# The scan's stationary matrix and the context's rest tile widened from 64 to 128 columns

## The chip, the cores and the metric

The kernel runs on one core of a Trainium2 chip. The metric is the device time of one launch in microseconds (us). Two kinds of time appear below: the times of timed runs, and the span of one execution that the hardware profiler recorded, from its first instruction to its last.

## The reference

Two attention layers share a context of 154 rows per batch. Layer 0 ends with a linear recurrence over the sequence, whose states are what the change is about:

```python
x = residual + _mha(layernorm(x), layernorm(ctx), W_qkv, ...)     # layer 0, 8 heads
U = (layernorm(x) @ W_in.T + b_in) @ Bmat                          # (2, 2048, 64)
def step(s, u_t):
    s = silu(s @ A.T) + u_t                                        # 64 states
    return (s, s)
_, states = lax.scan(step, zeros, U)                               # 2048 steps
x = x + states @ Cmat + mod
...
k = (ctx @ Wk + bk); v = (ctx @ Wv + bv)                           # layer 1, 16 heads of 64
scores = where(mask == 0, -inf, q k^T / 8); out = softmax(scores) v @ Wo + bo + x
return layernorm(out) * gamma + beta
```

## The kernel before, in words

The program has four parts one after the other, with a barrier between them: the preparation of layer 0 (`prepare_layer0`), layer 0 over 16 blocks of 256 tokens (`run_layer` with layer 0), the part between the layers (`scan_and_prepare_layer1`), and layer 1 over 16 blocks (`run_layer` with layer 1). In the two layers the order of each engine's work is written out by a list of due times; the change leaves that list alone.

The part between the layers does two things at once. The first is the recurrence. The 2048 steps are cut into 128 chunks of 16 steps, all chunks advance together, and two rounds of 16 steps (32 scan steps) bring the states to where they no longer change. One scan step is one product on TensorE and one SiLU on ScalarE. The product (line 772) has `aa` as its stationary matrix, which is A stored so that 128 rows (64 states `h`, 64 inputs `u`) go in and 64 rows come out, and 256 moving columns (2 batches of 128 chunks). The SiLU (line 831) reads the bank `Z` and writes the states into `hu`; the next scan step on TensorE waits for it (semaphore `h_ready`), and the SiLU waits for the product (`z_ready`).

The second is layer 1's keys and values from the context. Between two scan steps TensorE does some "pieces" of these products, in the order of the list `jobs`: after each of the scan steps 0 to 15 two pieces of the keys (line 791: stationary a 128x128 piece of `Wk`, moving the 320 context columns `ct`), and after each of the steps 16 to 31 one piece of the values (line 795: stationary a piece of the context, moving 512 columns of `Wv`). The values come in groups: group 2 is the rest of the context, the 26 rows of each batch that are left after 128, padded to 32 each, so 64 columns (`cT_rest`); groups 0 and 1 are the 128 full rows of each batch. The order is 2, 0, 1 for the first half of the value heads and again 2, 0, 1 for the second, four pieces each. Steps 16 to 19 thus carry rest pieces, steps 20 to 27 pieces of the full rows, steps 28 to 31 rest pieces of the second half; what is left of the second half runs after the scan.

All these products are float32, and each shows as two loads and two matmuls in the profile.

VectorE keeps the low parts of keys and values, splits the weights `Wq` and `Wo` (one transfer each into one `staging` buffer; the transfer of `Wo` waits until `Wq` is split), and after the last scan step tests whether the states have settled (lines 924 to 933) before it keeps the last three value jobs. Its order is fixed: keys 0 to 3, the split of `Wq`, keys 4 to 7, the first values job (the rest), the split of `Wo`, the next two values jobs, the test and the remaining values.

The helpers that the change touches: `evacuate_context` copies the transposed context from PSUM to `ct` and `ct_rest` on ScalarE, and the job "aa" of `prepare_layer0` copies the transposed A to `keep["aa"]` on ScalarE.

Of the kernel before, what the change touches and what calls it, by code (L numbers as in the profile page):

```python
# [14 lines left out]
F32 = mybir.dt.float32  # L15
F32R = mybir.dt.float32r
I32 = mybir.dt.int32
ALU = mybir.AluOpType
ACT = mybir.ActivationFunctionType
AX_X = mybir.AxisListType.X  # L20

P = 128
D = 512
KC = D // P
BATCH, SEQ = 2, 2048
# [5 lines left out]
KEYS = 154  # L31
MAIN = P
REM = KEYS - MAIN
GAP = 32
SECOND = MAIN + GAP
CW = 2 * SECOND
# [8 lines left out]
STATE = 64  # L45
EPS = 1e-5
SCALE = 1.0 / 8.0
MASKED = 3.0e38
NO_KEY = 2.0e38
CHUNK = 16  # L50
CHUNKS = SEQ // CHUNK
# [141 lines left out]
def build(nc, a, y_dram):  # L193
    scratch = nc.dram_tensor("x1_dram", (TOKENS, D), F32, kind="Internal").ap()
    with ExitStack() as ctx:
        sb, sem = makers(nc, ctx)
        keep = dict(
            ident=sb("ident", [P, P], F32),

            hu=sb("hu", [P, BATCH, CHUNK, 1 + CHUNKS], F32),  # L200
            aa=sb("aa", [P, STATE], F32),
            cc=sb("cc", [P, D], F32),


            room_in=sem("room_in"),
            cx_padded=sem("cx_padded"),
            cx_in=sem("cx_in"),
            bank=[ctx.enter_context(nc.psum_tensor(f"bank{i}", [P, 512], F32)) for i in range(8)],
        )
        with ExitStack() as c1:  # L210
            with ExitStack() as cr:
                keep["room"] = cr.enter_context(nc.sbuf_tensor("room", [P, 2, KC * 2 * D], F32, side="right"))
                with ExitStack() as c0:
                    sb0, _ = makers(nc, c0)
                    l0 = attention_tensors(sb0, "0", KC)
                    l0 |= dict(
                        wu=[sb0(f"wu_{x}", [P, KC, P], F32R) for x in ("high", "low")],
                        ubias=sb0("ubias", [P, 1], F32),
                        mod=sb0("mod", [P, BATCH, D], F32),
                        fresh=sb0("fresh", [P, TILES, D], F32),  # L220
                    )
                    with ExitStack() as cp:
                        prepare_layer0(nc, cp, sem, a, keep, l0, in_turns(a["x"]))
                    keep["cx"] = cr.enter_context(nc.sbuf_tensor("cx1", [P, 3, D], F32, side="right"))
                    keep["bk"] = cr.enter_context(nc.sbuf_tensor("bk_col", [P, 2 * KC], F32, side="right"))
                    with ExitStack() as cw:
                        run_layer(nc, cw, sem, 0, keep, l0, in_turns(a["x"]), in_tiles(scratch),
                                  [a[w].rearrange("(k p) n -> p k n", p=P) for w in ("Wk", "Wv")], early=a)
                sb1, _ = makers(nc, c1)
                l1 = attention_tensors(sb1, "1", 2 * KC)  # L230
                l1 |= dict(
                    kbd_dram=nc.dram_tensor("kbd1_dram", (P, 2 * KC, 2, 2, KEYS // 2), F32, kind="Internal").ap(),
                    mask=sb1("mask", [P, BATCH, KEYS], F32),
                    gamma=sb1("gamma", [P, D], F32),
                    beta=sb1("beta", [P, D], F32),
                )
                with ExitStack() as cs:
                    scan_and_prepare_layer1(nc, cs, sem, a, keep, l1)
            with ExitStack() as cw:  # L239
                run_layer(nc, cw, sem, 1, keep, l1, in_tiles(scratch), in_turns(y_dram), gain=(a["gamma"], a["beta"]))  # L240
# [59 lines left out]
def evacuate_context(nc, bank, ct, rest, group):  # L300

    if group < BATCH:
        return nc.scalar.activation(ct[:, :, SECOND * group:SECOND * group + MAIN], bank[:].rearrange("p (k c) -> p k c", k=KC), ACT.Copy)
    x = bank[:, 0:KC * 2 * GAP].rearrange("p (k c) -> p k c", k=KC)
    for b in range(BATCH):
        nc.scalar.activation(ct[:, :, SECOND * b + MAIN:SECOND * (b + 1)], x[:, :, GAP * b:GAP * (b + 1)], ACT.Copy)
    return nc.scalar.activation(rest[:], x, ACT.Copy)


def context_tile(ct, rest, group, k):  # L310
# [31 lines left out]
def prepare_layer0(nc, ctx, sem, a, keep, l0, x_tile):  # L342

    sb, _ = makers(nc, ctx)
    bank, ident = keep["bank"], keep["ident"]
# [13 lines left out]
    rest = sb("values_rest", [P, D], F32R)  # L359
    ct, ct_rest = sb("cnT", [P, KC, CW], F32), sb("cnT_rest", [P, KC, 2 * GAP], F32)  # L360
# [71 lines left out]
    @block.scalar  # L432
    def _(act):
        column = lambda x: x.rearrange("(c p) -> p c", p=P)
        for e in range(2):
            act.dma_start(a2[:, STATE * e:STATE * (e + 1)], a["A"]).then_inc(prog_in, 16)
        act.dma_start(pp[:], a["pp"][:, 0:MAIN, :].rearrange("b p n -> p b n")).then_inc(prog_in, 16)
        act.dma_start(wp[:], a["W_prog"].rearrange("(c p) n -> p c n", p=P)).then_inc(prog_in, 16)
        act.wait_ge(padded, 2)
        act.dma_start(ppr[0:REM, :, :], a["pp"][:, MAIN:KEYS, :].rearrange("b p n -> p b n")).then_inc(prog_in, 16)  # L440
        act.dma_start(g1c[:], column(a["g1"]), allow_slow_non_contiguous=True).then_inc(col_in, 16)
        act.dma_start(b1c[:], column(a["beta1"]), allow_slow_non_contiguous=True).then_inc(col_in, 16)
        act.dma_start(bqk[:], column(a["b_qkv"][0:2 * D]), allow_slow_non_contiguous=True).then_inc(col_in, 16)

        def with_affine(dst, src, k):
            return nc.scalar.activation(dst, src, ACT.Identity, bias=b1c[:, k:k + 1], scale=g1c[:, k:k + 1])

        for n, (kind, i) in enumerate(jobs):
            if (kind, i) in by_dve:
                continue  # L450
            act.wait_ge(filled, n + 1)
            x = bank[n % 8]
            if kind == "ctxT":
                act.wait_ge(col_in, 16 * 3)
                for k in range(KC):
                    last = with_affine(ct[:, k, 0:MAIN], x[:, P * k:P * k + P], k)
            elif kind == "wT":
                m, r = divmod(i, KC)
                last = nc.scalar.activation(wt[:, m, :, P * r:P * r + P], by_chunk(x), ACT.Copy)
            elif kind == "keys":  # L460
                if i == 0:
                    act.wait_ge(zeroed, 1)
                for e in range(2):
                    rows = slice(HD * e, HD * e + HD)
                    last = keys_high(nc, by_batch(x[rows, :]), bqk[rows, KC + i:KC + i + 1], head_keys(l0, i, e, 0, slice(0, BATCH)))
            elif kind == "aa":
                last = nc.scalar.activation(keep["aa"][:], x[:, 0:STATE], ACT.Copy)
            elif kind == "wprogT":
                last = nc.scalar.activation(wpt[:], x[0:64, :], ACT.Copy)
            elif kind == "mean":  # L470
                last = nc.scalar.activation(mean[:], x[0:64, 0:BATCH], ACT.Copy, scale=1.0 / KEYS)
            elif kind == "wu":
                last = nc.scalar.activation(wur[:], by_chunk(x), ACT.Copy)
            elif kind == "ubias":
                last = nc.scalar.activation(l0["ubias"][:], x[:, 0:1], ACT.Copy)
            elif kind == "mod":
                last = nc.scalar.activation(l0["mod"][:, i, :], x[:], ACT.Copy)
            last.then_inc(drained, 1)
# [198 lines left out]
def scan_and_prepare_layer1(nc, ctx, sem, a, keep, l1):  # L677
# [4 lines left out]
    sb, _ = makers(nc, ctx)  # L682
    bank, ident, hu, aa = keep["bank"], keep["ident"], keep["hu"], keep["aa"]
# [6 lines left out]
    sto, stq = staging[:].rearrange("p (k n) -> p k n", n=D), staging[:].rearrange("p (k n) -> p k n", n=W)  # L690
    late = stk.rearrange("p (s a) (u x) -> p u s a x", a=2, x=P)[:, :, :, :, 0:KEYS // 2]
    k_dram = l1["kbd_dram"]
    ct, ct_rest = sb("cT", [P, KC, CW], F32), sb("cT_rest", [P, KC, 2 * GAP], F32)
    rest = sb("values_rest1", [P, D], F32R)

    bv = [l1["gamma"], l1["beta"]]
    ones = sb("ones1", [P, 1], F32)
    mask_in = sb("mask_int", [P, BATCH, KEYS], I32)
    ends = sb("ends", [STATE, BATCH, CHUNKS], F32)
    diff, limit, good = sb("diff", [STATE, BATCH, CHUNKS], F32), sb("limit", [STATE, 1], F32), sb("good", [STATE, 1], F32)  # L700
    flag = sb("unsettled", [1, 1], I32)
# [16 lines left out]
    Z, GOODS, FIRST_BANK = 0, 1, 2  # L718
# [49 lines left out]
    def _(pe):  # L768
        def scan_step(moving, s):

            pe.wait_ge(h_ready, s + 1)
            nc.tensor.matmul(bank[Z][0:STATE, 0:BATCH * CHUNKS].rearrange("p (b c) -> p b c", b=BATCH), aa[:], moving,
                             start=True, stop=True).then_inc(z_ready, 1)

        def before(t):
# [90 lines left out]
    def _(dve):  # L866
# [43 lines left out]
        nc.vector.tensor_copy(ends[:], state(CHUNK - 1)).then_inc(ends_kept, 1)  # L910
        dve.wait_ge(small_in, SMALL)
        step.then(nc.vector.tensor_scalar(l1["nbq"][:], l1["nbq"][:], -SCALE, None, ALU.mult))
        nc.vector.tensor_scalar(l1["mask"][:], mask_in[:], 0, MASKED, ALU.is_equal, ALU.mult)
        dve.wait_ge(bv_in, 16 * 2)
        dve.wait_ge(zeroed, 5)
        keep_values(FIRST_VALUES)
# [421 lines left out]
```

## Time and the profile before

| what | value |
|---|---|
| timed runs before | 1278.38, 1279.38, 1279.41 us, median 1279.38 |
| the profiled execution, whole time | 1277.37 us |
| its span | 1275.6 us |
| mean granted TensorE clock | 0.986 of full speed |
| TensorE busy with matmuls | 1219.0 us, 96% of the span |
| the part between the layers, first to last instruction | 471.17 to 541.38 us of the span |

The engines are written PE (TensorE's matmuls), PEld (its weight loads, which overlap the matmuls), DVE (VectorE), ACT (ScalarE), POOL (GpSimd) and SPq (the DMA issues of SyncE). An operation such as `128*64 128x256` on PE is a product with a stationary tile of 128 rows and 64 columns, whose moving operand gives 256 columns. A note in square brackets is the idle time of the engine before that row and what ended it; "issue" means that the profile shows nothing that the engine waited for. PEclk is the clock that TensorE was granted, 1.00 being 2.4 GHz and 0.50 being 1.2 GHz.

### The profile page before, as it was taken

How to read it: one execution, taken by the hardware profiler on the slowest of the kernel's cores; microseconds unless marked ns; L12 is line 12 of the kernel's file. 1: busy time of each engine (PE TensorE's matmuls, PEld its weight loads, DVE VectorE, ACT ScalarE, POOL GpSimd, SP SyncE). 2: the span in 40 equal slices, each digit the busy share in tenths (PEclk: the TensorE clock that was granted, in tenths of full speed). 3: DMA queues.
4: the chain of work that ended last, by engine and by line, in shares of the span. 5: the costliest groups of instructions: out<-in, count | busy, mean ns of one | idle time of the engine just before them, and what ended most of it. 6: DMA issues, size and time to landing. Idle time of an engine off the chain costs nothing.

```text
span 1275.6 us, 27587 instructions
## 1 busy us (share of the span) xinstructions
PE 1219.0 (96%) x8323; PEld 1088.9 (85%) x8323; DVE 875.9 (69%) x2868; ACT 727.4 (57%) x2515; POOL 756.2 (59%) x1437
## 2 busy tenths in 40 slices
PE   3989999999999959899999999999999999999996
PEld 2689999999999944389999999999999999999995
DVE  3768777777777624866776676777677677767764
ACT  1366666666666624166665655666566566656662
POOL 5257878878877750034645655664665566466556
PEclk8989999999999989999999999999999999999999
DMA  8034222222121122320001100101110010011000
GB/s 229 34 123 147 68 67 68 60 69 72 52 75 59 51 102 87 46 67 1 20 16 34 35 10 26 35 21 40 49 34 10 26 34 16 20 34 34 10 9 34
DMA packets 44846, 64.56 MB, mean 51 GB/s; under 512 B 14773, under 2 KB 17077, under 8 KB 44701
## 3 DMA queue, kind: packets, MB, share of 16 engines
q1 hardware_dynamic: 41580, 62.56, 15.9%
q8 instruction: 69, 1.13, 0.4%
q10 hardware_dynamic: 3121, 0.25, 0.2%
q14 instruction: 76, 0.62, 0.2%
HBM read 44.76 MB, written 18.04 MB: 49 GB/s over the span
## 4 chain that ended last, share of the span: by engine, by line
PE 56%; POOL 0%; DVE 0%; ACT 0%; DMA 0%; POOLq 0%; issue 0%
PE bank L188 15%; PE bank L190 15%; PE bank L189 15%; PE bank L1084 7%; PE bank L1052 2%; PE bank L1095 1%; PE bank L1094 1%; PE bank L1045 1%; DMA ring_l<-x_dram 0%; DVE ring_l L1232 0%; DVE xT_low_l L1189 0%; POOLq L239 0%; ACT L1157 0%; POOL ring_l L1301 0%; POOL ring_l L1305 0%
## 5 line engine op out<-in xcount | busy, mean ns | idle before, releaser
L1276 POOL TENSOR_TENSOR normed_l<-probs_l,inv_l 128x256 f32<-128x256 f32 x384 | 235.4, 613 | 352.3 <-DVE inv_l L1216 346.5
L1157 ACT ACTIVATE probs_l<-bank,least_l 128x154 f32<-128x154 f32 x768 | 291.1, 390 | 6.9 <-DVE least_l L1204 3.6
L1140 ACT ACTIVATE probsT_high_l<-bank 128x384 fp32r<-128x384 f32 x384 | 189.2, 493 | 145.3 <-PE bank L1084 144.2
L1220 DVE TENSOR_TENSOR probsT_low_l<-bank,probsT_high_l 128x384 fp32r<-128x384 f32 x384 | 211.3, 550 | 45.4 <-ACT probsT_high_l L1140 44.3
L188 PE MATMUL bank<-xT_high_l,wq_high 128*128 128x256 f32 x768 | 232.6, 303 | 4.0 <-DVE xT_low_l L1189 4.0
L190 PE MATMUL bank<-xT_high_l,wq_low 128*128 128x256 f32 x768 | 217.4, 283 | 0.0
L189 PE MATMUL bank<-xT_low_l,wq_high 128*128 128x256 f32 x768 | 217.1, 283 | 0.0
L1209 DVE CUSTOM_DVE_ANT_0 bank<-bank,mask 128x154 f32<-128x154 f32 x512 | 152.2, 339 | 67.1 <-PE bank L190 67.1
L1084 PE MATMUL bank<-ident,normed_l 128*128 128x128 f32 x1152 | 187.9, 272 | 0.0
L188 PE MATMUL bank<-wo_high,catT_high_l 128*128 128x512 f32 x384 | 161.2, 420 | 2.5 <-DVE ring_l L1232 2.5
L1084 PEld LDWEIGHTS bank<-ident,normed_l 128*128 128x128 f32 x1152 | 144.7, 140 | 20.4
L1157 ACT ACTIVATION_READ_ACCUMULATOR probs_l<-bank,least_l 128x1 f32 x768 | 159.6, 208 | 0.0
L1147 ACT ACTIVATE catT_high_l<-bank 128x256 fp32r<-128x256 f32 x192 | 74.1, 386 | 143.9 <-PE bank L1095 124.8
L188 PEld LDWEIGHTS bank<-xT_high_l,wq_high 128*128 128x128 f32 x768 | 146.6, 191 | 10.4 <-issue 6.7
L189 PEld LDWEIGHTS bank<-xT_low_l,wq_high 128*128 128x128 f32 x768 | 146.8, 191 | 5.5 <-issue 3.6
L190 PE MATMUL bank<-wo_high,catT_low_l 128*128 128x512 f32 x384 | 151.3, 394 | 0.0
L189 PE MATMUL bank<-wo_low,catT_high_l 128*128 128x512 f32 x384 | 151.2, 394 | 0.0
L190 PEld LDWEIGHTS bank<-xT_high_l,wq_low 128*128 128x128 f32 x768 | 146.5, 191 | 0.0
L1135 ACT ACTIVATE qT_high_l<-bank,nbq 128x256 fp32r<-128x256 f32 x192 | 91.0, 474 | 84.0 <-PE bank L190 84.0
L1280 POOL TENSOR_TENSOR normed_l<-probs_l,inv_l 128x104 f32<-128x104 f32 x384 | 138.3, 360 | 0.0
L188 PE MATMUL bank<-kbd,qT_high_l 128*128 128x308 f32 x384 | 136.3, 355 | 1.5 <-ACT probs_l L1157 1.5
L1197 DVE TENSOR_TENSOR catT_low_l<-bank,catT_high_l 128x256 fp32r<-128x256 f32 x192 | 80.3, 418 | 60.9 <-ACT catT_high_l L1147 60.4
(197 smaller groups left out, 2928.2 us busy)
## 6 DMA issues: line engine op xcount, KB each, us to landing
fresh<-in_x_dram SPq DMA_DIRECT2D x32, 256.0 KB, 2.8
ring_l<-in_x_dram SPq DMA_DIRECT2D x32, 256.0 KB, 3.0
x_dram<-out_l SPq DMA_DIRECT2D x32, 256.0 KB, 2.1
ring_l<-x_dram SPq DMA_DIRECT2D x32, 256.0 KB, 2.8
y_dram<-ring_l SPq DMA_DIRECT2D x32, 256.0 KB, 2.0
room<-in_W_qkv_dram SPq DMA_DIRECT2D x3, 1024.0 KB, 12.7
room<-in_Wk_dram SPq DMA_DIRECT2D x1, 2048.0 KB, 8.4
room<-in_Wv_dram SPq DMA_DIRECT2D x1, 2048.0 KB, 8.0
```

The costliest lines, as they stand in the source:

```text
L188: nc.tensor.matmul(out, sh, mh, start=start, stop=False)
L189: nc.tensor.matmul(out, sh, ml, start=False, stop=False)
L190: return nc.tensor.matmul(out, sl, mh, start=False, stop=stop)
L1084: last = nc.tensor.transpose(PT[it.nth % 2][:, P * c:P * c + P], normed[:, side, P * c:P * c + P], ident[:])
L1135: nc.scalar.activation(qt[0][:, n % QUERIES, :], bank_of["Q", n, 0][:, 0:BLOCK], ACT.Identity, bias=l["nbq"][:, u:u + 1]).then_inc(s["q_hi ...
L1140: nc.scalar.activation(pt[0][:, n % 2, :, P * j:P * j + P], by_chunk(PT[it.nth % 2], 3), ACT.Copy).then_inc(s["pt_high"], 1)
L1157: last = nc.scalar.activation(probs[:, it.nth % PROBS, SECOND * h:SECOND * h + KEYS], S[it.nth % 2][:, KEYS * h:KEYS * h + KEYS], ACT.Exp, ...
L1197: nc.vector.tensor_tensor(low, bank_of["PV", n, 0][:, 0:BLOCK], high.bitcast(F32), ALU.subtract).then_inc(s["O_split"], 1)
L1209: last = nc.vector.tensor_tensor_reduce(out=cols, in0=cols, in1=l["mask"][:, batch_of(block_of(n)), :], scale=1.0, scalar=NO_KEY, op0=ALU. ...
L1220: nc.vector.tensor_tensor(low, by_chunk(PT[it.nth % 2], 3), high.bitcast(F32), ALU.subtract).then_inc(s["pt_split"], 1)
L1276: nc.gpsimd.tensor_tensor(y[:, 0:2 * P].rearrange("p (h k) -> p h k", h=2), mains, by.unsqueeze(2).to_broadcast([P, 2, MAIN]), ALU.mult)
L1280: nc.gpsimd.tensor_tensor(twice, rest.unsqueeze(1).to_broadcast([P, 2, 2, REM]), by.unsqueeze(1).unsqueeze(3).to_broadcast([P, 2, 2, REM]) ...
```

## The change

`aa` gets 128 columns: ScalarE writes the same 64 columns twice, and the scan's product writes 128 rows of `Z`, of which rows 64 to 127 repeat rows 0 to 63 and are not read. `cT_rest` gets 128 columns in layer 1: `evacuate_context` copies the 64 columns twice, and the products of group 2 write 128 rows, of which the lower half is not read. Layer 0's own rest tile keeps 64 columns. The integer mask is no longer loaded into a tensor of its own but into the memory of the float mask, and is converted there in place.

```diff
-            aa=sb("aa", [P, STATE], F32),
+            aa=sb("aa", [P, 2 * STATE], F32),
...
 def evacuate_context(nc, bank, ct, rest, group):
...
-    return nc.scalar.activation(rest[:], x, ACT.Copy)
+    for again in range(rest.shape[2] // (2 * GAP)):
+        last = nc.scalar.activation(rest[:, :, 2 * GAP * again:2 * GAP * (again + 1)], x, ACT.Copy)
+    return last
...
             elif kind == "aa":
-                last = nc.scalar.activation(keep["aa"][:], x[:, 0:STATE], ACT.Copy)
+                for e in range(2):
+                    last = nc.scalar.activation(keep["aa"][:, STATE * e:STATE * (e + 1)], x[:, 0:STATE], ACT.Copy)
...
-    ct, ct_rest = sb("cT", [P, KC, CW], F32), sb("cT_rest", [P, KC, 2 * GAP], F32)
+    ct, ct_rest = sb("cT", [P, KC, CW], F32), sb("cT_rest", [P, KC, P], F32)
...
-    mask_in = sb("mask_int", [P, BATCH, KEYS], I32)
+    mask_in = l1["mask"][:].bitcast(I32)
...
-            nc.tensor.matmul(bank[Z][0:STATE, 0:BATCH * CHUNKS].rearrange("p (b c) -> p b c", b=BATCH), aa[:], moving,
+            nc.tensor.matmul(bank[Z][:, 0:BATCH * CHUNKS].rearrange("p (b c) -> p b c", b=BATCH), aa[:], moving,
                              start=True, stop=True).then_inc(z_ready, 1)
...
-        nc.vector.tensor_scalar(l1["mask"][:], mask_in[:], 0, MASKED, ALU.is_equal, ALU.mult)
+        nc.vector.tensor_scalar(l1["mask"][:], mask_in, 0, MASKED, ALU.is_equal, ALU.mult)
```

## Rows read from the trace of the kernel before

**Rows 1.** The page, the chain that ended last, by engine, share of the span

```profile
PE 56%; POOL 0%; DVE 0%; ACT 0%; DMA 0%; POOLq 0%; issue 0%
```

**Rows 2.** Stretches of the scan: length, busy us of PE, PEld, DVE, ACT, POOL; PEclk; DMA

```profile
477.60:481.10 3.50, 3.48 (x7) 1.47 (x7) 0.00 (x0) 0.38 (x1) 2.21 (x2) 0.51 0.99 297
481.10:507.00 25.90, 25.90 (x85) 12.16 (x85) 13.57 (x21) 12.74 (x35) 0.00 (x0) 1.00 0.11 28
507.00:512.21 5.21, 5.21 (x17) 2.20 (x17) 2.52 (x9) 2.56 (x7) 0.00 (x0) 1.00 0.75 289
512.21:525.22 13.01, 13.01 (x34) 3.86 (x32) 12.17 (x16) 3.03 (x8) 0.00 (x0) 1.00 0.85 97
525.22:530.52 5.30, 5.30 (x18) 2.07 (x17) 2.32 (x5) 1.51 (x4) 0.00 (x0) 1.00 0.00 2
```

**Rows 3.** Timeline, one scan step with two key pieces (start, length, engine, operation)

```profile
488.50 0.65 PE L772 MATMUL bank<-hu,aa 128*64 128x256 f32 x2
...
489.07 0.84 PEld L791 LDWEIGHTS bank<-cT,room 128*128 128x128 f32 x4 [0.39 <-issue]
489.07 1.34 PE L791 MATMUL bank<-cT,room 128*128 128x320 f32 x4
...
490.35 0.19 PEld L772 LDWEIGHTS bank<-hu,aa 128*64 128x64 f32 x2 [0.44 <-issue]
```

**Rows 4.** Timeline, one scan step with a rest piece, up to the next

```profile
509.63 0.59 PE L772 MATMUL bank<-hu,aa 128*64 128x256 f32 x2
...
510.07 1.02 PE L795 MATMUL bank<-room,cT_rest 128*64 128x512 f32 x2
510.26 0.38 ACT L831 ACTIVATE hu<-bank 64x256 f32<-64x256 f32 x1 [0.50 <-PE bank L772]
...
510.69 0.37 PEld L772 LDWEIGHTS bank<-hu,aa 128*64 128x64 f32 x2 [0.49 <-ACT hu L831]
...
510.92 0.59 PE L772 MATMUL bank<-hu,aa 128*64 128x256 f32 x2
```

**Rows 5.** Timeline, two successive scan steps with pieces of the full rows

```profile
520.32 0.65 PE L772 MATMUL bank<-hu,aa 128*64 128x256 f32 x2
...
521.95 0.65 PE L772 MATMUL bank<-hu,aa 128*64 128x256 f32 x2
```

**Rows 6.** Timeline after the scan, value pieces of the full rows one behind another

```profile
531.48 0.19 PEld L795 LDWEIGHTS bank<-room,cT 128*128 128x128 f32 x1 [0.24 <-issue]
...
531.91 0.19 PEld L795 LDWEIGHTS bank<-room,cT 128*128 128x128 f32 x1 [0.24 <-issue]
```

**Rows 7.** Line 795 by shape: duration in ns min/median/max, first and last start

```profile
L795 PEld LDWEIGHTS bank<-room,cT x32: 186/189/190, 512.7 to 536.9; 128*128 128x128 f32 x32
...
L795 PEld LDWEIGHTS bank<-room,cT_rest x16: 134/134/137, 507.3 to 529.6; 128*64 128x64 f32 x16
```

**Rows 8.** Timeline, ScalarE where the two copies are made

```profile
12.30 0.59 ACT L469 ACTIVATE wprogT<-bank 64x512 f32<-64x512 f32 x1 [0.77 <-PE bank L652]
...
473.17 0.42 ACT L307 ACTIVATE cT_rest<-bank 128x256 f32<-128x256 f32 x1
...
475.90 1.28 ACT L831 ACT_TABLE_LOAD   x1 [2.31 <-POOL kbd L760]
```

**Rows 9.** Timeline, VectorE from the first values job to the end of the part

```profile
512.51 0.68 DVE L896 TENSOR_TENSOR cx<-bank,gamma 64x512 f32<-64x512 f32 x1 [0.93 <-PE bank L795]
...
516.90 2.29 DVE L327 CAST wo_high<-staging 128x4096 fp32r<-128x4096 f32 x1
...
530.24 0.42 DVE L924 TENSOR_TENSOR diff<-hu,ends 64x256 f32<-64x256 f32 x1 [2.80 <-ACT hu L831]
...
540.69 0.69 DVE L893 TENSOR_TENSOR v<-cx,v 128x512 fp32r<-128x512 f32 x1
```

**Rows 10.** The transfer of Wo: its issue, and its median us to landing

```profile
503.41 0.38 SPq L748 DMA_DIRECT2D staging<-in_Wo_dram  x1
...
staging<-in_Wo_dram SPq DMA_DIRECT2D x1, 2048.0 KB, 8.0
```

## The prediction

> **What bounds the kernel now.** I read the chain that ended last first: matmuls hold 56% of it and no other engine 1% [rows 1], the remainder lies on the weight loads and transfers that the line leaves out, so a TensorE stretch that gets shorter is worth its length unless another engine is next. The change touches only the part between the layers, so I went to its stretches next. From 481.10 to 530.52 us TensorE shows busy for every microsecond at the full clock [rows 2]. That looks like an engine at its limit, and the reader should distrust it: the modelled ends of the matmuls cover the gaps. So I measured periods, from one scan step to the next, in the timeline.
>
> There are three kinds of steps. Steps with two key pieces repeat every 1.85 us (488.50 to 490.35) [rows 3]; steps with a piece of the full context rows every 1.63 us (520.32 to 521.95) [rows 5]; steps with a rest piece every 1.29 us (509.63 to 510.92) [rows 4]. The last two do the same amount of streaming: 2 matmuls of 256 columns for the scan and 2 of 512 for the piece. They differ in the stationary tile alone, 128x128 against 128x64, the scan's own being 128x64. So the natural experiment is in the trace already: where neighbours have equal tiles, 0.34 us a step is missing.
>
> What should a step take? Where value pieces with 128 columns follow each other after the scan, their loads are 0.43 us apart (531.48 to 531.91) [rows 6], so a half product of 512 columns streams in 0.43 us, one of 256 in 0.215 and one of 320 in 0.269. A rest or value step then needs 2 x 0.215 + 2 x 0.43 = 1.29 us, just what the rest steps take: no loss there. A key step needs 2 x 0.215 + 4 x 0.269 = 1.505 us against 1.85: 0.345 us is lost. The loads show where: the first load after each switch waits 0.39 or 0.44 us for nothing that the profile shows [rows 3], while in a rest step the scan's load waits for the SiLU and for nothing else [rows 4].
>
> The Trainium skill (TensorEngine Tiling, Key Properties) says that a change of tiling mode, unlike one of tile, drains TensorE. The trace agrees in kind: the loss is there where the column count changes. The page gives no price; with the some 128 cycles that TensorE: Matmul & The Clock Gate (NX overlap and the wall clock below it) gives a drain, an estimate of 0.05 us a switch, two switches in each of 22 steps would give back 2.3 us, against the 7.5 us that the same steps give below by their rows.
>
> **The change part by part.**
>
> *Scan product with 128 columns.* Steps 2 to 15 fill 481.10 to 507.00, 25.90 us [rows 2]. Without switches: 14 x 1.505 = 21.07. Saved 4.83. Steps 16 to 19 take 5.21 us [rows 2] against 4 x 1.29 = 5.16: saved 0.05, as only the first has a switch. Steps 20 to 27 take 13.01 us [rows 2] against 8 x 1.29 = 10.32: saved 2.69. Steps 28 to 31 again have one switch at their head, 0.05. Step 1 lies in 477.60 to 481.10, 3.50 us at 0.51 of the clock [rows 2]; at half speed its streaming is 2 x 1.505 = 3.01, so between 0 and 0.49 is lost; I take 0.3, below the middle of a full-speed step's loss and the upper bound, since the clock rises when it rises and some of what is saved is then streamed slowly. Step 0 is hidden: step 1 waits for its SiLU, which waits for POOL's memset (the table load at 475.90 sits behind it) [rows 8]. Sum over the scan: 4.83 + 0.05 + 2.69 + 0.05 + 0.3 = 7.92 us.
>
> *What the wider loads cost.* A load of 128 columns takes 0.189 us, one of 64 takes 0.134 [rows 7], so 64 scan loads and 16 rest loads grow by 0.055 each, 4.4 us if all were exposed, 0 if all hide. I take 0: the 128-column loads of rows 6 are paced by the 0.43 us stream, not by themselves. The tightest place is the scan's first load, which waits for the SiLU. In a rest step it starts at 510.69 and its matmul at 510.92 [rows 4], 0.23 us later, when the stream comes free; 0.189 fits in that. The loop over ScalarE has room too: from 509.63 the product takes 0.59, the SiLU ends at 510.64, the load starts at 510.69, so 1.06 us plus 0.19 makes 1.25, under 1.29. A key step has 1.505.
>
> The Trainium skill (TensorE: Matmul & The Clock Gate, LDWEIGHTS) lets a load's time go with its columns, which speaks against this change; by its formula 64 more columns would cost an estimated 0.053 us a load, and 80 of them 4.3 us if they stood on the path. Rows 7 agree with the slope.
>
> *Second copy of the rest tile.* One more ScalarE operation of 0.42 us [rows 8], in front of step 0's key pieces, which end with much room before the SiLU of step 0 comes; ScalarE itself then waits 2.31 us for POOL. Cost 0; with that cover gone, 0.42. *Second copy of aa.* Another short copy ahead of one that waits 0.77 us for TensorE [rows 8]: 0. The doubled outputs cost the products nothing, as a product streams its moving columns. *Mask in place*: the same transfer and the same conversion, one tensor less: 0.
>
> *What is late next.* A faster scan pays only if VectorE keeps up, since after the last SiLU it works without a break to the end of the part: from 530.24 to 540.69 + 0.69 = 541.38 [rows 9], 11.1 us that the change doesn't shorten. Ahead of that it waited 2.80 us for the SiLU, so its work since 512.51 ended at 527.44, 14.93 us of it, begun 0.93 after waiting for the rest values of step 19 [rows 9]. That begin moves up by what the steps up to 19 save, 4.83 + 0.05 + 0.3 = 5.18 us; the steps after it save 2.69 + 0.05 = 2.74 of VectorE's 2.80. It just fits: scan and VectorE arrive together, and any further saving in steps 20 to 31 would be lost. The split of Wo inside this stretch starts at 516.90 and would come at 511.72. Its transfer was issued at 503.41 and lands 8.0 us later, at 511.41 [rows 9, 10]; the issue follows the split of Wq, which follows keys 3 (kept after step 9), moved up by 0.3 + 7 x 0.345 = 2.7 us. Landing near 508.7, 3 us early. The part then ends 7.92 us sooner and layer 1 starts that much earlier.
>
> **Sum.** The profiled execution took 1277.37 us: the span of 1275.6 and 1.77 around it. It becomes 1269.45. The median of the timed runs stands 2.01 above it, at 1279.38; the forecast is 1279.38 - 7.92 = 1271.5 us.
>
> **The rivals.**
>
> *The clock gate moves in my favour.* TensorE was at the full level while it worked for 1.3 us and idled for 2.6 ahead of step 1, and fell to 1.2 GHz in the 3.5 us of step 1 [rows 2]. The copy puts the key pieces of step 0 0.42 us later, and the whole of layer 1's start shifts against the gate. If the fall is avoided at step 1, that step takes 1.505 instead of about 3.2, another 1.7 us: 1269.8. Nothing in one trace says where the fall then lies. Chance 0.10.
>
> *The wider loads land on the path.* Then 4.4 of the 7.9 go: 1275.9. For it: the scan's load can't be pulled ahead of its wait for the SiLU, and the slack in the loop is 0.04 us. Against it: rows 6. Chance 0.10.
>
> *The change doesn't do what it says.* If the 0.345 us belongs to changing between two chains of products with different banks and operands, and not to the tile's width, all is as before: 1279.4. Against it: rest steps change banks and operands just as often and lose nothing [rows 4]. Chance 0.06.
>
> *Slower: the clock falls in the scan.* TensorE streams 128 columns out where it streamed 64, and the stretch 481 to 530 is all at 1.00 [rows 2]. If the granted clock stayed at 1.2 GHz beyond step 1, each us of a stretch that streams without gaps would cost half a us. It takes 15.8 us more of the low level to eat the gain and 21 us to come out 2.6 us (0.2%) slower; the whole scan at half the clock would add its streaming once more, some 21.07 + 5.16 + 10.32 + 5.16 = 41.7 us, so 1279.4 - 7.9 + 41.7 = 1313. Against it: the engine has fewer gaps than before, and the low level is seen in step 1 alone, behind idle time. Chance 0.06, most of it for a partial fall just over that point.
>
> **How the numbers follow.** The forecast has the remaining 0.68. Faster: 0.68 + 0.10 + 0.10 = 0.88; within 0.2%, which is about what a measurement of this kernel can tell from no change: 0.06; slower 0.06. The range reaches down to the clock's gift with the runs' own spread of 0.5 us, 1269.2, and up to the exposed loads, 1276.0; it leaves out 0.12 and the tails of the cases within. For the forecast alone, step 1 between 0 and 0.49 and the runs' spread of 1 us give 1270.5 to 1272.8.
>
> **What the new profile would show.** Right: key steps 1.5 us apart and value steps 1.29, both with 128*128 tiles; no load of line 772, 791 or 795 in the scan that waits 0.4 us for "issue"; VectorE's wait ahead of line 924's successor near 0 instead of 2.80 us; the scan's last SiLU about 7.9 us earlier and layer 1's first product near 533.8. Wrong: periods unchanged (not the width); periods of 1.35 to 1.4 in value and rest steps, with the load row ending where the matmul starts (wider loads exposed); a VectorE wait for the transfer of Wo, or an end of VectorE's chain after the last SiLU (VectorE became the bound); PEclk under 1.00 between 481 and 522 (the clock).

## The result, and the profile after

The change made the kernel faster by what was forecast: median 1270.67 us over 4 runs (1269.73 to 1271.08) against 1278.88 us for the kernel before over 4 runs, a ratio of 0.9936 with a 95% interval of 0.9919 to 0.9953. That is 8.2 us; the forecast was 7.9. Beside other kernels on one chip, later, it came out at 1271.41 against 1277.93, a ratio of 0.9943 (0.9929 to 0.9957). The profiled execution took 1271.08 us with a span of 1269.3.

The lines of the changed kernel are numbered 3 higher: 775 is the scan's product, 794 the keys, 798 the values. First the same stretches of the scan as in [rows 2], cut at the new starts of steps 1, 2, 16, 20, 28 and at the end of the scan's last piece:

```profile
478.46:481.61 3.15, 3.15 (x6) 2.19 (x7) 0.00 (x0) 0.38 (x1) 2.19 (x2) 0.51 1.01 291
481.61:502.88 21.27, 21.27 (x85) 16.03 (x84) 12.41 (x18) 12.75 (x35) 0.00 (x0) 0.99 0.06 13
502.88:508.04 5.16, 5.16 (x17) 3.00 (x16) 3.59 (x12) 2.56 (x7) 0.00 (x0) 1.00 0.94 316
508.04:518.36 10.32, 10.32 (x33) 6.02 (x32) 9.66 (x13) 3.03 (x8) 0.00 (x0) 1.00 1.23 161
518.36:523.52 5.16, 5.16 (x17) 3.00 (x16) 4.74 (x8) 1.51 (x4) 0.00 (x0) 1.00 0.07 9
```

TensorE shows busy for the whole of every stretch, as it did before. The same steps fit into 21.27 us that took 25.90, and into 10.32 that took 13.01: the busy column could not tell the loss then and can't tell its absence now. Periods can. The timeline of a key step, a rest step and two value steps of the changed kernel, which answer to [rows 3, 4, 5]:

```profile
489.30 0.59 PE L775 MATMUL bank<-hu,aa 128*128 128x256 f32 x2
489.52 0.94 PEld L794 LDWEIGHTS bank<-cT,room 128*128 128x128 f32 x4
489.74 1.24 PE L794 MATMUL bank<-cT,room 128*128 128x320 f32 x4
...
490.55 0.46 PEld L775 LDWEIGHTS bank<-hu,aa 128*128 128x128 f32 x2
...
490.81 0.59 PE L775 MATMUL bank<-hu,aa 128*128 128x256 f32 x2
...
504.17 0.59 PE L775 MATMUL bank<-hu,aa 128*128 128x256 f32 x2
...
505.46 0.59 PE L775 MATMUL bank<-hu,aa 128*128 128x256 f32 x2
...
511.68 0.42 PEld L775 LDWEIGHTS bank<-hu,aa 128*128 128x128 f32 x2 [0.44 <-ACT hu L834]
511.91 0.59 PE L775 MATMUL bank<-hu,aa 128*128 128x256 f32 x2
...
513.20 0.59 PE L775 MATMUL bank<-hu,aa 128*128 128x256 f32 x2
```

Key steps are 1.51 us apart (1.85 before), value steps 1.29 (1.63 before), rest steps 1.29 as before. The loads ahead of the key pieces no longer show 0.39 us of idle time, those ahead of the scan no longer 0.44. In value steps the scan's load now waits for the SiLU, as it did only in rest steps before, and its matmul follows 0.23 us later (511.68 to 511.91) with the wider tile too. The loads themselves did get longer (line 798 by shape, duration in ns min/median/max), to answer [rows 7]:

```profile
L798 PEld LDWEIGHTS bank<-room,cT x32: 186/190/190, 508.3 to 529.8; 128*128 128x128 f32 x32
...
L798 PEld LDWEIGHTS bank<-room,cT_rest x16: 187/188/190, 503.1 to 522.7; 128*128 128x128 f32 x16
```

And VectorE with the last SiLU, to answer [rows 9], and the transfer of Wo, to answer [rows 10]:

```profile
508.34 0.68 DVE L899 TENSOR_TENSOR cx<-bank,gamma 64x512 f32<-64x512 f32 x1 [0.92 <-PE bank L798]
...
512.73 2.29 DVE L329 CAST wo_high<-staging 128x4096 fp32r<-128x4096 f32 x1
...
522.59 0.69 DVE L896 TENSOR_TENSOR v<-cx,v 128x512 fp32r<-128x512 f32 x1
...
522.93 0.38 ACT L834 ACTIVATE hu<-bank 64x256 f32<-64x256 f32 x1 [0.98 <-PE bank L775]
...
523.34 0.42 DVE L927 TENSOR_TENSOR diff<-hu,ends 64x256 f32<-64x256 f32 x1
...
533.78 0.69 DVE L896 TENSOR_TENSOR v<-cx,v 128x512 fp32r<-128x512 f32 x1
```

```profile
501.63 0.38 SPq L751 DMA_DIRECT2D staging<-in_Wo_dram  x1
...
staging<-in_Wo_dram SPq DMA_DIRECT2D x1, 2048.0 KB, 10.5
```

VectorE ends its earlier work at 523.28, the SiLU ends at 523.31, the test of the states starts at 523.34: the wait of 2.80 us is gone, and the two arrive together.

### The profile page after: what moved, and what is told of

Same layout as the page of the kernel before. It is cut to its first block, busy times and chain, and to the rows that moved or that the text cites. A ratio compares the mean times of both kernels' runs of the same rounds, so it can differ in the third digit from the quotient of the medians.

```text
span 1269.3 us, 27589 instructions
## 1 busy us (share of the span) xinstructions
PE 1214.6 (96%) x8323; PEld 1099.8 (87%) x8323; DVE 876.2 (69%) x2868; ACT 727.8 (57%) x2517; POOL 756.2 (60%) x1437
## 4 chain that ended last, share of the span: by engine, by line
PE 57%; POOL 0%; ACT 0%; DVE 0%; POOLq 0%; issue 0%
PE bank L188 15%; PE bank L190 15%; PE bank L189 15%; PE bank L1087 7%; PE bank L1055 2%; PE bank L1098 1%; PE bank L1097 1%; PE bank L1048 1%; DVE ring_l L1235 0%; POOLq L239 0%; ACT L1160 0%; POOL ring_l L1304 0%; POOL ring_l L1308 0%; ACT probs_l L1160 0%; POOL ring_l L1294 0%
```

## The experiments

Two kernels widen one tile each, a third uses a width between, and the changed kernel ran beside them on the same chip (before: 1277.93 us). One takes the mask alone. Four more ask what bounds the part now; they ran on another chip beside the kernel before (1278.38 us there), and not beside the changed kernel. In the cuts of code a minus marks a line of the changed kernel, unless another is named, and `...` marks what is left out.

**Only the scan's matrix widened.**

```diff
-    ct, ct_rest = sb("cT", [P, KC, CW], F32), sb("cT_rest", [P, KC, P], F32)
+    ct, ct_rest = sb("cT", [P, KC, CW], F32), sb("cT_rest", [P, KC, 2 * GAP], F32)
```

> Only the scan's matrix gets 128 columns, the rest tile keeps 64. Theory (every change between a 64-column and a 128-column stationary tile costs some 0.17 us): key steps stay at 1.51 us and value steps at 1.29, as in the changed kernel, but the 8 rest steps now alternate 128 with 64 and go from 1.29 to 1.63 us. The scan ends 8 x 0.345 = 2.8 us later than in the changed kernel: about 1273.4 us, 5.5 below before. Rival (the scan's tile alone matters, as it is in every step; the rest tile's width does not): rest steps stay at 1.29 us and the time is that of the changed kernel, 1270.7.

Measured: 1273.85 us (1273.06 to 1275.19), ratio to before 0.9964 (0.9952 to 0.9976), 2.4 us above the changed kernel's 1271.41 and 4.1 below before, where 2.8 and 5.5 were expected. The timeline shows the scan's second product, two rest steps and then two value steps:

```profile
478.97 0.70 PE L775 MATMUL bank<-hu,aa 128*128 128x256 f32 x2 [1.52 <-ACT hu L834]
...
503.23 0.70 PE L775 MATMUL bank<-hu,aa 128*128 128x256 f32 x2
504.87 0.70 PE L775 MATMUL bank<-hu,aa 128*128 128x256 f32 x2
506.50 0.70 PE L775 MATMUL bank<-hu,aa 128*128 128x256 f32 x2
...
510.81 0.59 PE L775 MATMUL bank<-hu,aa 128*128 128x256 f32 x2
512.10 0.59 PE L775 MATMUL bank<-hu,aa 128*128 128x256 f32 x2
```

Rest steps, which lost nothing as long as both tiles had 64 columns, now take 1.63 us, and value steps 1.29. The rival, that only the scan's tile matters, is out. It is the periods that show it, more than the time: in this profile step 1 ran at the full clock, after a wait of 1.52 us in place of 2.37 (step 0's key pieces had run at 0.50), and took 1.62 us (478.97 to 480.59) in place of the changed kernel's 3.15. So the part, from its first transfer to layer 1's first transfer, is only 0.7 us longer than in the changed kernel (63.45 against 62.72), and layer 1 behind it, where the clock was at 0.50 from 542 to 548 us of the span, is 1.5 us longer (736.0 against 734.6).

**Only the rest tile widened.**

```diff
-            aa=sb("aa", [P, 2 * STATE], F32),
+            aa=sb("aa", [P, STATE], F32),
...
-                for e in range(2):
-                    last = nc.scalar.activation(keep["aa"][:, STATE * e:STATE * (e + 1)], x[:, 0:STATE], ACT.Copy)
+                last = nc.scalar.activation(keep["aa"][:], x[:, 0:STATE], ACT.Copy)
...
-            nc.tensor.matmul(bank[Z][:, 0:BATCH * CHUNKS].rearrange("p (b c) -> p b c", b=BATCH), aa[:], moving,
+            nc.tensor.matmul(bank[Z][0:STATE, 0:BATCH * CHUNKS].rearrange("p (b c) -> p b c", b=BATCH), aa[:], moving,
```

> Only the rest tile gets 128 columns, the scan's matrix keeps 64. Theory: key and value steps are as before (1.85 and 1.63 us), and the 8 rest steps, which had equal tiles before, now switch too: 1.63 us in place of 1.29. The scan ends some 2.7 us later than before: about 1281.6 us, slower than the kernel before. Rival (the loss does not hang on the tiles' widths, but on changing between two chains of products): rest steps stay at 1.29 us, time as before, 1278.9.

Measured: 1281.57 us (1278.93 to 1282.59), ratio 1.0025 (1.0015 to 1.0035): slower than before by 3.6 us, where 2.7 was expected and the interval reaches from 1.9 to 4.5. In the profile the part is 2.3 us longer than before (72.76 against 70.47). The timeline, two key steps and two rest steps:

```profile
490.40 0.65 PE L774 MATMUL bank<-hu,aa 128*64 128x256 f32 x2
492.25 0.65 PE L774 MATMUL bank<-hu,aa 128*64 128x256 f32 x2
...
510.32 0.65 PE L774 MATMUL bank<-hu,aa 128*64 128x256 f32 x2
511.95 0.65 PE L774 MATMUL bank<-hu,aa 128*64 128x256 f32 x2
```

Half of the change, made alone, costs time: its products now differ from the scan's. A loss that came from going back and forth between two chains of products would have left the rest steps at 1.29 us.

**Both tiles with 96 columns.**

```diff
-            aa=sb("aa", [P, 2 * STATE], F32),
+            aa=sb("aa", [P, 96], F32),
...
-    ct, ct_rest = sb("cT", [P, KC, CW], F32), sb("cT_rest", [P, KC, P], F32)
+    ct, ct_rest = sb("cT", [P, KC, CW], F32), sb("cT_rest", [P, KC, 96], F32)
...
-            nc.tensor.matmul(bank[Z][:, 0:BATCH * CHUNKS].rearrange("p (b c) -> p b c", b=BATCH), aa[:], moving,
+            nc.tensor.matmul(bank[Z][0:96, 0:BATCH * CHUNKS].rearrange("p (b c) -> p b c", b=BATCH), aa[:], moving,
```

> Scan's matrix and rest tile get 96 columns (64 and a repeat of the first 32), so no tile equals another's 128 columns, yet all are over 64. Theory in the form that only the step from at most 64 columns to more than 64 counts: all periods as in the changed kernel (1.51 and 1.29 us), about 1270.7 us. Rival (the column counts must be equal): key and value steps 1.85 and 1.63 us, rest steps 1.29, as before: 1278.9 us.

Measured: 1271.15 us (1269.83 to 1271.59), ratio 0.9942 (0.9929 to 0.9956), the changed kernel's time. A key step, a rest step and a value step in its timeline:

```profile
489.89 0.59 PE L776 MATMUL bank<-hu,aa 128*96 128x256 f32 x2
491.40 0.60 PE L776 MATMUL bank<-hu,aa 128*96 128x256 f32 x2
...
503.25 0.59 PE L776 MATMUL bank<-hu,aa 128*96 128x256 f32 x2
504.54 0.59 PE L776 MATMUL bank<-hu,aa 128*96 128x256 f32 x2
...
509.70 0.59 PE L776 MATMUL bank<-hu,aa 128*96 128x256 f32 x2
510.99 0.59 PE L776 MATMUL bank<-hu,aa 128*96 128x256 f32 x2
```

The periods are 1.51, 1.29 and 1.29 us. In the rest step both tiles have 96 columns; in the key step and the value step the scan's 96 stand beside pieces of 128. The tiles need not be equal; 96 goes with 128, 64 does not. The Trainium skill (TensorEngine Tiling (Array Packing), Available Configurations) lists column tilings of 128, 64 and 32 and does not say where 96 belongs; by these periods it goes with 128.

**The changed kernel again.**

> The changed kernel itself, beside the others on the same chip: both theories say 1270.7 us, key steps at 1.51 and value steps at 1.29 us.

Measured: 1271.41 us (1269.16 to 1271.74), scan steps 1.51 and 1.29 us apart.

**The mask alone**, on the kernel before, whose lines the minus marks here:

```diff
-    mask_in = sb("mask_int", [P, BATCH, KEYS], I32)
+    mask_in = l1["mask"][:].bitcast(I32)
...
```

> The kernel before, with only the mask's part of the change: the integer mask is loaded into the float mask's memory and converted in place. Theory: same transfer, same conversion of 0.32 us, nothing waits for it: the time of before, 1278.4 us within 1. Rival (moving the tensors behind it in memory, or the conversion in place, costs or gives part of the change's effect): a difference of over 1.5 us.

Measured: 1279.22 us beside 1278.53 for the kernel before, ratio 1.0000 (0.9986 to 1.0013). No effect is seen; the interval leaves room for less than 2 us either way, and none for the whole gain.

**Last rest copies on GpSimd**, from the changed kernel. VectorE's eight small copies of the second half's rest values, which stand after the last SiLU, go to GpSimd behind a semaphore:

```diff
+        pool.wait_ge(ends_kept, 2)
+        for dst, src in scatter_rest(l1, KC * 1, rest):
+            nc.gpsimd.tensor_copy(dst, src).then_inc(consts, 1)
...
+                if half == 1:
+                    nc.vector.tensor_tensor(rest[2 * GAP:P, :], full, rest[0:2 * GAP, :].bitcast(F32), ALU.subtract).then_inc(ends_kept, 1)
+                    return
```

> The changed kernel, with the 8 small copies of the second half's rest values (2.37 us of VectorE after the last SiLU) moved to GpSimd, which is idle there; on GpSimd the like copies of layer 0 take 8 x 0.52 us. Theory (after the last SiLU VectorE alone sets the end of the part): VectorE's tail gets 2.4 us shorter until it meets TensorE's last value product, after which 1.9 us of VectorE's work remain: the part ends 1.6 us sooner, some 1269.1 us against 1270.7 to 1271.4 of the changed kernel. Rival (TensorE's remaining products after the scan set the end): no gain, 1271 us.

Measured: 1269.95 us (1269.47 to 1271.09), ratio to before 0.9931 (0.9918 to 0.9945): 0.7 to 1.5 us under the two medians of the changed kernel, too near their spread to be read from times. The profile shows the part itself: from its first transfer to layer 1's first transfer it is 61.20 us (472.42 to 533.62), against 62.72 (472.01 to 534.73) in the changed kernel, 1.5 us less. The profiled execution as a whole took no less (1271.09 us): its part began 0.4 us later and its layer 1 was 1.1 us longer (735.7 against 734.6). Its timeline:

```profile
528.53 4.30 POOL L771 CAST v<-values_rest 26x256 fp32r<-26x256 f32 x8 [47.40 <-DVE values_rest L906]
...
531.30 0.69 DVE L895 TENSOR_TENSOR cx<-bank,beta 128x512 f32<-128x512 f32 x1 [0.76 <-PE bank L801]
```

VectorE waits 0.76 us for TensorE's last product where in the changed kernel it had no wait there: VectorE's own work set the end of the part, and now TensorE's last product does, with VectorE's work on it behind.

**First rest copies on GpSimd.** The same with the first half's copies, which stand before the last SiLU. VectorE waits for them only at the second half's rest values.

```diff
+        pool.wait_ge(ends_kept, 2)
+        for dst, src in scatter_rest(l1, KC * 0, rest):
+            nc.gpsimd.tensor_copy(dst, src).then_inc(consts, 1)
...
+                if half == 1:
+                    dve.wait_ge(consts, 9)
...
+                if half == 0:
+                    nc.vector.tensor_tensor(rest[2 * GAP:P, :], full, rest[0:2 * GAP, :].bitcast(F32), ALU.subtract).then_inc(ends_kept, 1)
+                    return
```

> The changed kernel, with the same 8 copies of the first half's rest values moved to GpSimd: VectorE has 2.4 us less work ahead of the last SiLU. Theory (scan and VectorE just meet there, the scan is not held up): VectorE waits some 2.4 us for the last SiLU, the time stays at 1271 us. Rival (VectorE already came late and holds part of the gain back): the test of the states starts sooner and the time falls by what VectorE was late, up to 2.4 us.

Measured: 1270.89 us (1270.67 to 1272.00), ratio 0.9940 (0.9926 to 0.9954): no gain, as the theory says. But VectorE's waiting is not where I put it. Its timeline, then GpSimd's copies by duration (ns, min/median/max), and GpSimd's busy time in them in two stretches:

```profile
513.08 2.29 DVE L329 CAST wo_high<-staging 128x4096 fp32r<-128x4096 f32 x1 [2.24 <-DMA staging<-in_Wo_dram]
515.41 4.50 DVE L335 TENSOR_TENSOR wo_low<-staging,wo_high 128x4096 fp32r<-128x4096 f32 x1
...
523.88 0.42 DVE L935 TENSOR_TENSOR diff<-hu,ends 64x256 f32<-64x256 f32 x1 [0.16 <-ACT hu L837]
...
L771 POOL CAST v<-values_rest x8: 387/394/4477, 511.0 to 520.2; 26x256 fp32r<-26x256 f32 x8
...
513.20:515.67 2.47, 2.40 (x1) 1.00 1.38 95
515.67:520.20 4.53, 4.48 (x1) 1.00 1.02 78
```

Of the 2.4 us that were freed, 2.24 went into waiting for the weights Wo, and 0.16 into waiting for the SiLU. A third party arrives at nearly the same time. Of GpSimd's eight copies six took about 0.39 us; one took 2.4 us and one 4.48, and these two ran while VectorE split Wo and ended 0.3 us after its two instructions (515.37 and 519.91).

**Earlier first SiLU.** In the changed kernel ScalarE waited for GpSimd's clearing of the key matrix ahead of the first SiLU; the wait moves to the first key copy.

```diff
-        act.wait_ge(zeroed, 2)
         for step in range(SCAN_STEPS):
...
             if 0 <= i < U:
+                if step == 2:
+                    act.wait_ge(zeroed, 2)
```

> The changed kernel, with ScalarE's wait for GpSimd's clearing of the key matrix moved from ahead of the first SiLU to ahead of the first key copy that needs it, two steps later. Theory (step 1 waits for nothing but this): the first SiLU starts right after the table load, which comes 2.0 us sooner, and everything behind it moves up by 2.1 us: 1269.0 us. If TensorE's shorter idle time also spares it the fall to 1.2 GHz in step 1, another 1.6 us: 1267.4. Rival (the later work, transfers or VectorE, doesn't follow): less than 1 us.

Measured: 1268.76 us (1268.03 to 1270.44), ratio 0.9927 (0.9914 to 0.9941). In the profile the part is 59.03 us long (472.52 to 531.55), 3.7 us less, both expected terms together (step 1 began 2.0 us sooner, and steps 1 and 2 were 1.7 us shorter). The timeline, and then one row of the stretches with the granted clock:

```profile
475.24 1.28 ACT L834 ACT_TABLE_LOAD   x1
...
476.96 0.70 PE L775 MATMUL bank<-hu,aa 128*128 128x256 f32 x2 [0.35 <-ACT hu L834]
```

```profile
476.50:480.00 3.50, 3.15 (x13) 2.36 (x13) 0.00 (x0) 1.54 (x5) 3.27 (x5) 1.00 1.03 396
```

The scan's second product waits 0.35 us in place of 2.4, and the clock stays at 1.00 where it fell to 0.51: step 1 takes 1.62 us (476.96 to 478.58) in place of 3.15. The medians give 1.9 to 2.7 us of the 3.7. The profiled execution itself (1268.03 us) is 3.05 under that of the changed kernel, and it reached the part 0.5 us later (472.52 against 472.01); what the medians lack beyond that stays open.

**Both together.**

> Both edits together, the earlier first SiLU and the second half's rest copies on GpSimd. Theory: the gains add, 2.1 + 1.6 = 3.7 us below the changed kernel, about 1267.3 us, up to 1.6 us less if the clock's fall is spared. Rival (both shorten the same wait): no better than the better one alone, 1269 us.

Measured: 1267.42 us (1266.15 to 1268.24), ratio 0.9909 (0.9896 to 0.9923), the best kernel here: 11 us under before and 3.3 to 4.0 under the changed kernel. The part is 57.52 us (473.35 to 530.87), 5.2 less than in the changed kernel: the gains add.

## Why the prediction was right

**The loss is the change of tile width.** Shown from both sides: widening one tile alone moves the loss to just the steps whose tiles then differ, and the direction of the time follows (2.4 us above the changed kernel, 3.6 above the one before). The rest steps of the old trace were a fair sample of what all steps could be. The smaller price that the prediction set beside its own, 0.05 us a switch and 2.3 us in all, is out: the 22 steps gave 4.63 + 2.69 = 7.3 us. The runs don't tell whether the loss belongs to the columns loaded or to the rows written, which are the same number in each of these products.

**The first reading was wrong, and did no harm.** The prediction took what the chain that ended last leaves beside its 56% to lie on weight loads and transfers. In truth the chain does not reach the part that the change touches. Its first transfer is layer 1's:

```profile
541.64 2.55 DMA ring_l<-x_dram
```

From there to the end is 57.5% of the span. So that line says nothing of the scan; that a shorter scan is worth its length rests on the check of VectorE and on the measured 7.75 us of the part.

**The sum by its terms.** Steps 2 to 15 saved 25.90 - 21.27 = 4.63 (4.83 forecast; step 2 still began at the low clock). Steps 16 to 19 saved 0.05 and steps 20 to 27 saved 13.01 - 10.32 = 2.69, both as forecast to the hundredth. Step 1 gave 3.48 - 3.15 = 0.33 (0.3), a term that had been picked between 0 and 0.49. Steps 28 to 31, up to the last SiLU, gave 0.04 (0.05). Together 7.74 of 7.92; the part as a whole, from its first transfer to layer 1's first, shrank from 70.47 us (471.17 to 541.64) to 62.72, by 7.75.

**What the profiled pair shows and the sum left out.** The profiled executions differ by 1277.37 - 1271.08 = 6.3 us, not 7.75. The part began 0.84 us later (472.01 against 471.17), so layer 1's first product came at 534.78 and not near 533.8. Over the profiles of all runs here that begin lies anywhere from 471.11 to 473.35, and at 471.17, 471.33 and 473.05 in the three kernels whose scan matrix has 64 columns, so one pair can't lay it to the change. And layer 1 started worse: from its first transfer to its first query product it is 7.09 us (534.73 to 541.82) against 6.51 (541.64 to 548.15). The clock (the number before the last two) was already at its low level when TensorE resumed at 534.78, where before it fell 0.8 us after TensorE had resumed at 541.69. Two stretches of the kernel before and then one of the changed kernel:

```profile
542.00:542.50 0.50, 0.50 (x2) 0.19 (x1) 0.50 (x1) 0.00 (x0) 0.00 (x0) 0.98 0.00 0
542.50:543.00 0.50, 0.50 (x2) 0.25 (x1) 0.50 (x5) 0.00 (x0) 0.00 (x0) 0.50 0.71 172
...
533.50:534.00 0.50, 0.00 (x0) 0.00 (x0) 0.47 (x2) 0.00 (x0) 0.00 (x0) 0.50 0.00 0
```

The prediction had said that the start of layer 1 shifts against the gate and took it for a possible gift; here it was a small charge, 0.6 us, and 0.5 (7.02 us) in the second profile of the changed kernel. But layer 1 as a whole took 734.0 us in the profile before, 734.6 and 734.5 in those two, and 736.3 in the kernel with the mask's part alone, which has the tiles of before; so this charge lies within what differs from one execution to another. The medians, with 8.2 and 6.5 us, stand on both sides of 7.75. That 8.2 came within 0.3 us of the forecast is therefore partly luck; the terms of the part are what bears the forecast out.

**The wider loads cost nothing.** They grew from 134 to 188 ns, as the rows said, and every period is that of the stream. The rival with its 4.4 us on the path is out, with 0.04 us of slack in the loop by the prediction's count and 1.29 us measured in all 15 periods between the 16 later steps.

**VectorE just keeps up.** The forecast of 2.74 against 2.80 us came out as 523.28 against 523.31. The weak step was the one beside it: "Landing near 508.7, 3 us early". Wo took 10.5 us to land, not 8.0, so it came at 512.13 for a copy that began at 512.73, 0.6 us early. The stores of the keys, issued at 506.82 behind it, now ran beside its second half; before, they were issued at 510.99, when it had all but landed. First the kernel before, then the changed one:

```profile
510.99 4.22 SPq L752 DMA_DIRECT2D kbd_dram<-room  x4
...
506.82 6.38 SPq L755 DMA_DIRECT2D kbd_dram<-room  x4
```

The profiles of all runs fit this: Wo took 7.9 to 8.0 us in the three where the stores were issued 7.6 to 7.9 us behind it, and 9.6 to 10.9 us in the eight where they were issued 5.2 to 5.5 us behind it. No run moved the stores alone, so this cause is likely and not shown. I had moved each transfer by its own shift and kept its old duration, without asking which of them now overlap. It cost nothing here by 0.6 us of luck, and the run with the first copies on GpSimd shows it become the wait.

## What to carry to other kernels

When TensorE is busy all the time, measure the period of a repeating step and set it against what its columns need to stream; do it for each kind of step, since the kind without loss tells what the others lose. Products that alternate should not mix stationary tiles of 64 and of 128 columns: make all wide, or all 64. 96 beside 128 did as well as 128; widths between 64 and 96, and below 64, were not tried. Padding a tile with repeated columns cost only a longer load, which hid here; padding one of two did harm. When a stretch is pulled forward, redo the list of transfers that run at the same time: a landing time measured alone need not hold in company.

## What the runs showed of the hardware

- Alternating 128x64 and 128x128 tiles (float32) cost 0.34 us a step at the full clock, 0.17 us a change on average (1.85 against 1.51 us, 1.63 against 1.29); alternating 128x96 and 128x128 cost nothing (1.51 and 1.29 us in key and value steps).
- GpSimd's small copies took some 0.39 us each, and 2.4 and 4.48 us where they ran beside VectorE's splits of Wo (2.29 and 4.50 us); each of the two began after VectorE's instruction and ended 0.3 us behind its end. Beside VectorE's last values the eight took 4.30 us, 0.39 to 0.74 each. The Trainium skill (SBUF — State Buffer, SBUF: two separate sides) has the two engines share a port pair that one of them holds for a whole instruction; the two held copies agree.
- The clock fell to 1.2 GHz (0.51) in step 1 after TensorE had waited 2.4 us for the SiLU, and stayed at 2.4 GHz (1.00) when it waited 0.35 us, and when it waited 1.52 us in the kernel with only the scan's matrix widened.
